# Handing the stores of the hidden activation from SyncE's queue to GpSimd's in a post-LN layer with a ternary FFN

## The diff under test

The 256 stores of h to `h_scr`, and the wait for VectorE in front of each, go from SyncE's instruction stream to GpSimd's. GpSimd has no other work in this stage. Buffers, semaphores and all else stay.

```diff
                         epi_done[tc] = ("DV", dv_h)
-                        P.w("sync", "DV", dv_h)
+                        P.w("gpsimd", "DV", dv_h)
                         st_h[(hg, t)] = P.inc(
-                            "sync", "SH%d" % hp,
+                            "gpsimd", "SH%d" % hp,
                             lambda e, t=t, hg=hg, hp=hp: e.dma_start(
                                 h_scr[t, :, hg * 512:(hg + 1) * 512],
                                 hbuf2[hp]), 16)
```

## The computation

```
x = layernorm(x + attn(x))          # attn: u@W_b_rank@W_b_state -> butterfly -> @W_c_rank@W_c_model + D*u
x = layernorm(x + ffn(x))
# ffn, D=2048, HIDDEN=8192:
bit_linear(x,w,b): x_dq = round(x*127/max|x|) per token, w_dq = clip(round(w/mean|w|),-1,1), x_dq@w_dq.T + b
gate = silu(bit_linear(x, gate_w, gate_b)); val = bit_linear(x, val_w, val_b)
return bit_linear(gate*val, out_w, out_b)
```

## Baseline

| what | value |
|---|---|
| time, median of 2 runs | 7928.07 us (7906.65 to 7949.49) |
| profiled execution, its own time | 7969.77 us |
| span of the profiled core | 7968.0 us (cores: 7868.8 to 7968.0) |
| TensorE matmul busy | 3894.6 us, 49% |
| VectorE busy | 3046.3 us, 38% |
| ScalarE busy | 2802.8 us, 35% |
| GpSimd busy | 77.2 us, 1% |
| stage two, by the first and last bias matmul (L646) | 1699.7 to 4696.1 us |
| stores of h (256 KB each), issue to landing, median | 2.0 us |

### Profiler output for the unedited kernel

One profiled execution on the slowest core, in us unless ns is written; L12 is line 12 of the kernel. 1 busy time (PEld: TensorE's weight loads), 2 busy tenths in 40 slices (PEclk: granted clock), 3 DMA queues, 4 the chain that ended last, 5 costly groups with the idle time before them and its releaser, 6 DMA issues.

```text
span 7968.0 us, 47797 instructions; the slowest of 8 cores (7868.8 to 7968.0 us)
## 1 busy us (share of the span) xinstructions
PE 3894.6 (49%) x15464; PEld 1622.7 (20%) x15464; DVE 3046.3 (38%) x3096; ACT 2802.8 (35%) x2435; POOL 77.2 (1%) x196
## 2 busy tenths in 40 slices
PE   1111111167777777777777870143434252525256
PEld 1000000022222222222222220111212121212122
DVE  4333333412222221222221116764655556464740
ACT  3444444423232222222222225543433334342520
POOL 0000000000000000000000000000000000000000
PEclk6555555578888888888888885576767676767678
DMA  4445445423232222223232222224233333333335
GB/s 128 161 165 168 162 166 166 157 64 100 96 100 95 95 95 95 95 98 99 95 98 95 91 77 86 70 91 141 100 132 117 116 132 115 128 121 111 121 135 177
DMA packets 340300, 927.29 MB, mean 116 GB/s; under 512 B 20259, under 2 KB 53219, under 8 KB 290835
## 3 DMA queue, kind: packets, MB, share of 16 engines
q1 hardware_dynamic: 340052, 924.24, 34.6%
HBM read 789.95 MB, written 134.22 MB: 116 GB/s over the span
## 4 chain that ended last, share of the span: by engine, by line
PE 35%; DMA 22%; issue 14%; DVE 13%; ACT 12%; DVEq 2%; SPq 1%; ACTq 0%; POOLq 0%
PE p_a L648 12%; PE p_a L961 8%; DMA arena_bf<-oq_scr 6%; PE p_b L648 6%; DMA arena_f<-owt 5%; DMA arena_f<-vwt 4%; PE p_a L646 3%; DVE arena_f L887 3%; ACT arena_bf L284 2%; DMA arena_f<-ut 2%; ACT arena_bf L406 2%; ACT arena_bf L877 2%; ACT arena_bf L592 2%; DVE arena_f L414 2%; ACT arena_bf L594 2%
## 5 line engine op out<-in xcount | busy, mean ns | idle before, releaser
L877 ACT ACTIVATE arena_bf<-arena_f 128x1024 bf16<-128x1024 f32 x1024 | 1134.2, 1143 | 876.5 <-DVE arena_f L859 846.8
L648 PE MATMUL p_a<-arena_bf 128*128 128x512 bf16 x5472 | 1274.8, 387 | 0.0
L887 DVE SCALAR_TENSOR_TENSOR arena_f<-arena_bf,arena_f 128x1024 f32<-128x1024 bf16 x1024 | 1227.3, 1277 | 0.6 <-ACT arena_bf L877 0.3
L961 PE MATMUL p_a<-arena_bf 128*128 128x512 bf16 x4096 | 1037.2, 415 | 251.6 <-DMA arena_bf<-oq_scr 251.4
L906 PE MATMUL p_tr<-idb_s,arena_bf 128*128 128x128 bf16 x1024 | 96.7, 270 | 1331.6 <-DVE arena_bf L898 1331.6
L648 PEld LDWEIGHTS p_a<-arena_bf 128*128 128x128 bf16 x5472 | 515.2, 99 | 860.2 <-issue 331.2
L646 PE MATMUL p_a<-arena_f 1*128 1x512 f32 x684 | 396.1, 659 | 497.0 <-ACT arena_f L666 454.4
L648 PE MATMUL p_b<-arena_bf 128*128 128x512 bf16 x2720 | 632.9, 387 | 0.0
L600 DVE TENSOR_TENSOR arena_bf<-arena_bf 128x2048 bf16<-128x2048 bf16 x128 | 156.8, 1225 | 1206.9 <-ACT arena_bf L594 1195.6
L961 PEld LDWEIGHTS p_a<-arena_bf 128*128 128x128 bf16 x4096 | 419.4, 105 | 865.7 <-issue 498.0
L284 ACT ACTIVATE arena_bf<-arena_f 128x2048 bf16<-128x2048 f32 x192 | 366.0, 1907 | 350.6 <-DMA arena_f<-gwt 117.6
(11 more groups left out here) (108 smaller groups left out, 2668.5 us busy)
## 6 DMA issues: line engine op xcount, KB each, us to landing
arena_bf<-oq_scr SPq DMA_DIRECT2D x256, 1024.0 KB, 5.6
arena_f<-gwt SPq DMA_DIRECT2D x128, 1024.0 KB, 6.2
arena_f<-vwt SPq DMA_DIRECT2D x128, 1024.0 KB, 6.6
arena_f<-owt SPq DMA_DIRECT2D x128, 1024.0 KB, 6.0
h_scr<-arena_f SPq DMA_DIRECT2D x256, 256.0 KB, 2.0
arena_f<-h_scr SPq DMA_DIRECT2D x64, 1024.0 KB, 9.0
oq_scr<-arena_bf SPq DMA_DIRECT2D x64, 512.0 KB, 2.9
arena_f<-u SPq DMA_DIRECT2D x16, 1024.0 KB, 9.4
```

Source lines behind the costliest of these rows:

```text
L648: fn = lambda e, k=k, t=t, psl=psl, wsl=wsl: e.matmul(psl, B[:, B_XI + k * 2048 + t * 128: B_XI + k * 2048 + t * 128 + 128], wsl[:, k * 51 ...
L877: e_.activation(sg[:, HSL[hh]], src_c, AF.Sign, bias=col(C_HALF)))
L887: e_.scalar_tensor_tensor(lC[:, HSL[hh]], sg[:, HSL[hh]], col(C_K0 + j), src_c, ALU.mult, ALU.add))
L961: gbp=gbp, jj=jj, hh=hh: e_.matmul(p_a[:, bank * 512:(bank + 1) * 512], hitH[hh][:, jc * 256 + t2 * 128: jc * 256 + t2 * 128 + 128], owqb[ ...
```

## Forecast, written ahead of the run

The prediction took TensorE's idling at group boundaries, behind ScalarE's late value weights, as the limit. From 7928 us it took 188 us gain and added 30 us for slower stores: 7770 us, range 7710 to 7900.

## On the chip

The edit saved 1.4% of the run time.

| | before | after |
|---|---|---|
| time, median | 7935.23 us (8 runs, 7906.65 to 7964.0) | 7824.26 us (9 runs, 7810.28 to 7844.72) |
| ratio | | 0.986, 95% interval 0.9842 to 0.9878 |
| profiled core's span | 7968.0 us | 7832.1 us |
| TensorE idle until silu (L666) | 679.0 us in 15 waits | 589.6 us in 15 waits |
| VectorE idle until a store of h (L680) | 35.1 us | 120.8 us |

The change wins 111 us, 1.4%. On the mean of the eight cores, stage two from the first to the last tile maximum (L690) shrinks from 3041.1 to 2938.0 us, 103 us, and the last group's output weights end another 9 us sooner behind it. (The table of the kernel before gives stage two as 1699.7 to 4696.1 us; in the trace of the profiled core its first and last bias matmul start at 1672.9 and 4779.1 us.)

What follows compares the result with a forecast made beforehand.

Steps and rivals of the forecast that it cites:

- Most of the wait was worth nothing: ScalarE's 30 us idle per boundary for value weights: most lies inside the burst, so removing it gains nothing.
- The path: At each group boundary, value weights ending 12 us earlier move ScalarE's remaining work, the silus and TensorE up equally.
- The last group's 8 us: End of the last hidden group: comes about 8 us sooner, added to 180 us from 15 boundaries.
- the cost of the stores: GpSimd's later stores delay VectorE's eight two-buffer tiles: 0.5 to 1 us a store, 30 us in all.
- The gross gain: Fourth value add 12 us earlier per boundary, 180 us over 15, plus the last group's 8: 188 us before store costs.
- The strongest way to no gain: GpSimd's store lands 4 us later than SyncE's, VectorE's backlog grows 14 us a boundary, time about 7960 us.

## Afterwards

### Why the prediction was right in its direction and too large in its gain

**The main cause.** The next group's value weights are loaded during the last burst and not after it. With the stores still issued by GpSimd but the value loads held until the last tile is through, the kernel took 7922.44 us against 7916.18 before (ratio 1.0006): no gain. With everything on SyncE and only the loads moved ahead of the stores in its stream it took 7806.06 us (ratio 0.9868), where the change has 0.986. It was SyncE's waits, taken in order, and not the amount of its work, that held the weights back.

**Most of the wait was worth nothing.** The prediction said so, and so it came: ScalarE's wait for value weights fell by 416 us (452.7 to 36.8), its wait for VectorE's add rose by 298 us (119.6 to 417.8), because that add stands behind the burst's eight tiles on VectorE. TensorE's idle time until silu fell by 89 us in the profiled cores and by 94 us (664.8 to 571.2) on the mean of all eight, and the time by 111.

**The path.** That the value weights' end carries the output weights, the silus and TensorE with it was right: on the mean of eight cores the weights are done 6.6 us earlier and the group is 6.9 us shorter. The last group's 8 us were 9.3: from the last tile's maximum to the last output chunk's add 36.9 us in place of 46.2.

**The term that was too small** is the cost of the stores, "I put the loss at 0.5 to 1 us a store, 2 to 3 us a boundary, 30 us in all". (The sum takes the lower end: 2 to 3 us over 15 boundaries are 30 to 45 us.) The gross gain was right. All times here are counted from the end of the last add for the gate weights, and the last tile is the end of the eighth tile's maximum in the burst. With the last tile where it was before, the mean boundary would have won 11.9 us, where the forecast had 12 (the fourth value add at 47.06 us, less the last tile's 17.42 and the 17.7 us from the last tile to the fourth add after the change). It won 6.6, because the last tile came at 22.77 us. These 5.3 us, 80 us over 15 boundaries, have two parts:

- 1.7 us, 25 in all: GpSimd's store is back later. From the end of a tile's maximum to the landing of its store the median is 2.8 us by GpSimd and was 2.1 us by SyncE. With the value loads held until the burst's end and the stores on GpSimd, the last tile came at 19.09 us. This is all that the prediction had priced, and both the 0.7 us a store and the 30 us in all were near what was measured.
- 3.7 us, 55 in all: the stores run beside the early value loads, which the prediction put at nothing. The third load, 1 MB, makes 2.9 of them, for one store beside it came back too late for its buffer: with that load alone held until the burst's end, the last tile came at 19.84 us and the kernel took 7774.82 us (ratio 0.9814). The other 0.8 us no run takes apart.

The prediction moved the loads into the burst and counted what that frees, and never asked what they would meet there. The view of the DMA engines after the change, in 8 us around the third load at one boundary, tells it (mean busy share in tenths and rate over 40 slices, queues, issues):

```profile
DMA  8998000007897947748999998999999999965331
GB/s 338 358 430 328 0 0 0 0 0 154 184 143 82 92 51 113 123 102 225 307 287 246 236 307 297 389 389 389 369 420 389 389 502 379 481 277 195 133 123 72
...
q1 hardware_dynamic: 552, 1.08, 50.6%
q0 software_dynamic: 234, 0.77, 24.5%
...
arena_f<-vwt SPq DMA_DIRECT2D x1, 1024.0 KB, 7.5
h_scr<-arena_f POOLq DMA_DIRECT2D x2, 256.0 KB, 6.0
```

The loads' queue (q1) holds 51% of the DMA engines' time, the stores' (q0) 25%. The value load takes 7.5 us from issue to landing. The two stores beside it, issued 0.1 and 3.0 us behind it, take 6.9 and 5.1 us, where the median of all is 2.3. One tile of that burst sat 4.72 us until the first of the two gave its buffer back: the store was issued at 2774.87 us and landed at 2781.78, and the tile started at 2781.99. The Trainium skill ("DMA: Bandwidth & Descriptors", section "Issuing engines are not separate DMA queues") states that transfers started by different engines run on the same 16 DMA engines and interleave. The trace agrees: both queues are busy in the same 8 us, and the first store's 6.9 us are the price.

That two buffers are what turns this delay into lost time is shown directly: with four buffers for h, the stores on GpSimd and the loads as early as in the change, the kernel took 7721.3 us (ratio 0.976), 195 us under the kernel before. There the gross gain that the prediction had worked out, 188 us, is reached.

**The strongest way to no gain**, a store 4 us later each time, did not come: counted from the tile's maximum, the median store was 0.7 us later, and the one or two stores a boundary that took over 4 us to land (1.8 in the last burst, 0.1 before) were late for another reason, the load beside them.

What stays open: the 0.8 us above, and why the kernel with all value loads held until the burst's end, whose value weights are done 1.0 us later than before, has groups no longer than before. A matmul of stage two took 387 ns on average in the profiled core before and 384 after. In that execution of the kernel before it took 384 to 385 ns on cores 0 to 3 and 387 on cores 4 to 7, and 384 to 385 on every core after, so this belongs to the execution and not to the change. The two profiled spans differ by 136 us, more than the medians (111 us); the mean spans of all eight cores differ by 115.

### What to carry to other kernels

Read the waits of the queue that issues the transfers: a load that stands behind stores in one in-order stream starts when the last of those stores may, whoever is idle meanwhile; another order within the stream can be as good as another engine. A wait that ends in a load is worth only the part that lies behind the next thing in the chain, so follow what else holds that consumer. And ask what the freed transfer will run beside: a store whose buffer is wanted back soon needs a spare buffer before a 1 MB load is put next to it.

### What the runs showed of the hardware

- An issue of a 256 KB store took 539 ns on GpSimd and 320 ns on SyncE; from issue to landing the medians were 2.3 us and 2.0 to 2.1 us. GpSimd's issue also began later, 0.5 us behind the end of the tile's maximum against 0.1 us, so from the maximum to the landing the medians were 2.8 and 2.1 us. With the value loads held until the burst's end, moving all 256 stores to GpSimd cost nothing that can be measured (ratio 1.0006, 0.9992 to 1.0019). The Trainium skill ("DMA: Bandwidth & Descriptors", section "Latency and other measured facts") gives a first byte after about 600 ns for transfers of SyncE and about 1 us for GpSimd; the 0.2 to 0.3 us between the medians from issue to landing agree with it in sign and come out smaller.
- Adding a wait made the kernel faster: issuing one load 16 us later (19.9 in place of 4.2 us behind the gate weights) took 2 us off a group, since the stores beside it came back in time. By the ratios (0.9814 against 0.986) it is 36 us in all.
- On SyncE's queue a 256 KB store issued behind a 1 MB load landed 0.66 us after the load in the median of 120 cases, never before it, and took 6.1 us from issue to landing. With the store on GpSimd's queue and issued just behind the load, it landed 0.44 us before the load in the median, and took 6.5 us. A second queue let the store pass the load but did not make it quick.
